# Cross-attention and mixture of experts: four shared pairs among the last attention steps, normed rows kept in DRAM

## The edit

The number of shared pairs that run ahead of the experts goes from two to four, and their work is written between the instructions of the last attention steps. The transposed normalised rows that the gate needs are stored to DRAM by each attention step and loaded again for the shared expert, in place of normalising and transposing them a second time. The shared weights are loaded and split in attention steps 3 and 4, into tiles that are free by then. The routed output bias comes by a broadcast DMA, the shared output bias by a bias matmul in each pair. The last three pairs' gate exponentials are made by POOL's power operation, outside the routing chain. At the end the second routed result is weighted and added by POOL for all pairs, ordered by a table, and pairs 10 to 15 are combined before their shared result is added. Other tiles are laid over tiles that have died. The core of the diff:

```diff
-    EARLY = 2
-    LAST = 3
+    POOL_MADE, TABLE_LINKS = 27, 10
+    EARLY = 4
+    LATE = 3
+    PRE = 10
+    TAIL = PAIRS - 1
...
+    normed = nc.dram_tensor("normed", (PAIRS, P, KC * BR), f32, kind="Internal").ap()
+    normed_t = normed.rearrange("q p c -> p q c")
...
+        cxT = xg[:].rearrange("p j a c -> p (j a c)")[:, 0:2 * KC * BR].rearrange("p (j f) -> p j f", j=2)
...
+        combined = {8: (0, 1), 9: (2, 10), 10: (3, 11), 11: (4, 12), 12: (5, 13), 13: (6, 14), 14: (7, 15),
+                    15: (8,), 16: (9,)}
...
+                if s.r is None and s.offset == TAIL:
+                    sp.wait_ge(S["cT_ps"], PAIRS)
+                    load_normed(0)
+                    load_normed(1)
+                if (s - 2).of(PAIRS):
+                    store_normed(s - 2)
+
+            def store_normed(q):
+                sp.wait_ge(S["xn2T_sb"], q.v + 1)
+                sp.dma_start(normed_t[:, bass.ds(q.v, 1), :], xn2T[:].rearrange("p (a k) c -> p a (k c)", a=1))\
+                    .then_inc(S["normed_stored"], 16)
+
+            def load_normed(q):
+                sp.dma_start(cxT[:, q % 2], normed[q]).then_inc(c_loaded[q % 2], 16)
...
+            sp.dma_start(y_bias[:], rb2.rearrange("(a e) c -> a e c", a=1).broadcast_to((P, E, C)))\
+                .then_inc(S["y_bias_loaded"], 16)
...
+            scatter(At(PAIRS - 4), 0, 2)
+            inverse_deviations(At(PAIRS))
+            scatter(At(PAIRS - 4), 2, 4)
+            scatter(At(PAIRS - 3), 0, 2)
+            inverse_deviations(At(PAIRS + 1))
+            scatter(At(PAIRS - 3), 2, 4)
+            scatter(At(PAIRS - 2), 0, 4)
+            scatter(At(PAIRS - 1), 0, 4)
+
+
+            pool.wait_ge(S["late_glog_done"], LATE)
+            nc.gpsimd.tensor_tensor(late_gexp[:], e_base[:], late_glog[:], ALU.pow).then_inc(S["late_gexp_done"], 1)
...
-                    nc.gpsimd.tensor_tensor(y1, y1, weights.broadcast_to((P, 2, C)), ALU.mult)\
-                        .then_inc(S["c_weighted"], 1)
-                    wait_apart(pool, S["c_weighted"], q.v + 1)
-                    if q.of(PAIRS, EARLY):
-
-                        nc.gpsimd.tensor_tensor(y1, y1, shared_bias[:].unsqueeze(1).broadcast_to((P, 2, C)), ALU.add)\
...
+            for n, q in enumerate(y_order):
+                weights = keep[:, q, 4:8].rearrange("p (t k) -> p t k", k=TOPK)[:, :, 1:2].broadcast_to((P, 2, C))
+                pool.wait_ge(y_loaded[q], 16)
+                nc.gpsimd.tensor_tensor(yg_of(q, 1), yg_of(q, 1), weights, ALU.mult).then_inc(S["c_weighted"], 1)
+                pool.wait_ge(S["c_weighted"], n + 1)
+                pool.wait_ge(S["c_added"], n + 1)
+                nc.gpsimd.tensor_tensor(yg_of(q, 0), yg_of(q, 0), yg_of(q, 1), ALU.add).then_inc(S["c_out"], 1)
...
+            prob_transposed(At(PAIRS - 1))
             act.wait_ge(S["hidden_bias_loaded"], 16)
             nc.scalar.preload_act_table(ACT.Silu)
-            steps_early(shared_step)
-
-
-            for i in range(2):
-                act.wait_ge(scattered[i], 16 * 2 * TOPK * PAIRS // 2)
-            for e in range(E):
-                act.wait_ge(S["h_bias_ps"], e + 1)
-                copy(h_bias[:, e], bias_bank(e)[:]).then_inc(S["h_bias_sb"], 1)
+            y_high(At(PAIRS - 1))
+            c_gate(0, 0)
+            normalised(At(PAIRS - 2))
+            c_gate(0, 1)
+            normalised_transposed(At(PAIRS - 2))
+            tag(At(PAIRS - 2))
+            c_hidden_high(0, 0)
+            c_high(2)
+            c_hidden_high(0, 1)
+            normalised(At(PAIRS - 1))
+            c_gate(1, 0)
+            c_gate(1, 1)
+            normalised_transposed(At(PAIRS - 1))
+            tag(At(PAIRS - 1))
+            c_hidden_high(1, 0)
+            c_gate(2, 0)
+            c_hidden_high(1, 1)
+            c_gate(2, 1)
+            c_high(3)
+            act.wait_ge(S["pad_rows_known"], 1)
+            for e in range(SP_PADS, E):
+                pad(act, e)
+            c_hidden_high(2, 0)
+            c_hidden_high(2, 1)
+
+
+            act.wait_ge(S["z_ps"], PAIRS)
+            act.wait_ge(S["gate_ps"], PAIRS)
+            act.wait_ge(S["normed_stored"], 16 * PAIRS)
+            act.wait_ge(scattered[0], 16 * 2 * TOPK * (PAIRS // 2 - 1))
+            keep_h_bias(0, 4)
+            c_gate(3, 0)
+            c_gate(3, 1)
+            act.wait_ge(scattered[1], 16 * 2 * TOPK * (PAIRS // 2 - 1))
+            keep_h_bias(4, 5)
+            c_hidden_high(3, 0)
+            c_hidden_high(3, 1)
+            act.wait_ge(scattered[0], 16 * 2 * TOPK * PAIRS // 2)
+            keep_h_bias(5, 6)
+            act.wait_ge(scattered[1], 16 * 2 * TOPK * PAIRS // 2)
+            keep_h_bias(6, E)
...
+                slots(q - 2)
+                w = E * KC - 1
+                dve.wait_ge(S["w_hi"], E * KC)
+                nc.vector.tensor_tensor(rw1l[:, w, :], wstage[:, w % 2, 0:2 * F], rw1h[:, w, :], ALU.subtract)
+                c_hidden(0, 0)
+                dve.wait_ge(S["z_ps"], PAIRS)
+                nc.vector.tensor_tensor(two(xs, At(q)), B_Z[:].rearrange("p (t c) -> p t c", t=2), xr[q % 4][:],
+                                        ALU.add).then_inc(S["x2_done"], 1)
+                dve.wait_ge(S["x2_done"], PAIRS)
+                for t in range(2):
+                    last = nc.vector.bn_stats(bn2[:, q % 2, t, :], xs[:, 2 * q + t, :])
+                last.then_inc(S["bn2_done"], 1)
+                dve.wait_ge(S["bn2_done"], PAIRS)
+                for t in range(2):
+                    last = nc.vector.bn_aggr(mv[:, q % 2, 2 + t, :], bn2[:, q % 2, t, :])
+                last.then_inc(S["mv2_done"], 1)
+                c_hidden(0, 1)
+                top(q - 1, lambda: statistics_kept(q))
+                c_low(2)
+                slots(q - 1)
+                c_hidden_low(0)
+                c_hidden(1, 0)
+                c_hidden(1, 1)
+                nc.vector.tensor_tensor(rw2l[:, w, :], wstage[:, w % 2, 2 * F:2 * F + C], rw2h[:, w, :], ALU.subtract)\
+                    .then_inc(S["w_lo"], 1)
+                top(q)
+                c_hidden_low(1)
+                slots(q)
...
+                if PRE <= s - 2:
+                    q = s - 2
+                    dve.wait_ge(S["c_y_ps"], q + 1)
+                    dve.wait_ge(S["c_out"], y_order.index(q) + 1)
+                    nc.vector.tensor_tensor(yg_of(q, 0), C_Y[q % 2][:].rearrange("p (t c) -> p t c", t=2), yg_of(q, 0),
+                                            ALU.add).then_inc(S["c_final"], 1)
...
+                for q in combined.get(s, ()):
+                    dve.wait_ge(y_loaded[q], 16)
+                    if q < PRE:
+                        dve.wait_ge(S["c_base"], q + 1)
+                    for t in range(2):
+                        y0 = yg_of(q, 0)[:, t, :]
+                        last = nc.vector.scalar_tensor_tensor(y0, y0, keep[:, q, 4 + 2 * t:5 + 2 * t], xs[:, 2 * q + t, :],
+                                                              ALU.mult, ALU.add)
+                    last.then_inc(S["c_added"], 1)
...
+            last = At(PAIRS - 1)
+            prob_transposes(last)
+            pe.wait_ge(S["shared_lo"], KC + 1)
+            c_hidden(0, 0, 1)
+            values(last)
+            places(last - 2)
+            c_hidden(0, 1, 4)
+            project(last)
+            normalised_transposes(last - 1)
+            pe.wait_ge(S["y_lo"], PAIRS)
+            c_hidden(1, 0, 1)
+            gate(last - 1)
+            c_hidden(1, 1, 4)
+            places(last - 1)
+            c_hidden(2, 0, 1)
+            normalised_transposes(last)
+            c_hidden(2, 1, 2)
+            gate(last)
+            c_hidden(2, 2, 4)
+            places(last)
+            pe.wait_ge(S["x2_done"], PAIRS)
+            c_result(0)
+            c_hidden(3, 0, 4)
+            pe.wait_ge(S["counts_added"], PAIRS)
+            c_result(1)
+            h_biases(0, 6)
+            c_result(2)
+            h_biases(6, E)
+            c_result(3)
...
-                if (s + 1).of(hi, lo):
-                    q = s + 1
-                    pe.wait_ge(S["c_xn"], q.v + 1)
-                    wait(pe, S["c_lo"], q.v)
-                    transposes(C_XT, cxn[:, q.mod(2)]).then_inc(S["c_T_ps"], 1)
...
-            pe.wait_ge(S["shared_lo"], KC)
-            steps_early(shared_step, end=EARLY)
-            pe.wait_ge(c_hid[1], EARLY)
-            h_biases(0, 4)
-            pe.wait_ge(S["c_lo"], EARLY)
-            y_biases(0, 2)
-            steps_early(shared_step, EARLY)
-            h_biases(4, E)
-            pe.wait_ge(S["c_base"], EARLY)
-            y_biases(2, 4)
-            pe.wait_ge(S["y_bias_sb"], 3)
-            mm(y_bias_banks[2][:, 0:C], sel[:, E, :], bias[:, 2 * F:2 * F + C], True, True)\
-                .then_inc(S["y_bias_ps"], 1)
...
+            def c_result(q):
+                pe.wait_ge(S["c_hid_lo"], q + 1)
+                wait(pe, S["c_base"], min(q, PRE) - 1)
```

(190 more changed lines are left out.)

496 lines of the change are left out of this document (225 added, 271 removed).

## The computation

```python
def attention(m_q, m_kv, Wq, Wk, Wv, Wp, bp):        # m_q = layernorm(x), m_kv = ctx
    q, k, v = m_q @ Wq, m_kv @ Wk, m_kv @ Wv
    attn = softmax(einsum('bnc,bmc->bnm', q, k) * SCALE)
    y = einsum('bnm,bmc->bnc', attn, v)
    y = swapaxes(y, 1, 2).reshape(B, N, C)
    return y @ Wp + bp

def ffn(x, gate_w, gate_b, sw1, sb1, sw2, sb2, rw1, rb1, rw2, rb2):   # x = layernorm(x)
    shared = swiglu(x @ sw1 + sb1) @ sw2 + sb2       # swiglu(h): a, b = split(h); silu(a) * b
    probs = softmax(x @ gate_w + gate_b)
    cw = the two largest of probs, at their experts, else 0
    out_e = swiglu(x @ rw1[e] + rb1[e]) @ rw2[e] + rb2[e]
    return shared + sum over e of out_e * cw[:, e]

x = x + attention(layernorm(x), ctx, ...)
x = x + ffn(layernorm(x), ...)
```

## Where the time went without the edit

| what | before |
|---|---|
| median of three runs | 468.87 us |
| profiled execution, its own time | 469.28 us |
| span of its trace | 467.7 us |
| TensorE (PE) busy | 427.2 us, 91% |
| VectorE (DVE) busy | 358.9 us, 77% |
| ScalarE (ACT) busy | 258.7 us, 55% |
| GpSimd (POOL) busy | 274.6 us, 59% |
| mean granted TensorE clock | 0.953 of full speed |

### Its profile

The page is one execution under the profiler, slowest core; times in us unless marked ns, Lnnn a source line. Parts: engine busy times, 40 slices in busy tenths (PEclk is TensorE's granted clock), DMA queues, the critical chain, the costliest instruction groups (busy, mean ns, idle before and its releaser), DMA issues.

```text
span 467.7 us, 11891 instructions
## 1 busy us (share of the span) xinstructions
PE 427.2 (91%) x3093; PEld 394.3 (84%) x3094; DVE 358.9 (77%) x1029; ACT 258.7 (55%) x616; POOL 274.6 (59%) x321
## 2 busy tenths in 40 slices
PE   5789999999999748899999999999999979899982
PEld 4779999999999738588888888898888879889971
DVE  2777888888887658578778777787777736999997
ACT  2657777777777454444554444444454456556540
POOL 4711556466566574006666666666666673997871
PEclk9989999999999757899999999999999998999995
DMA  7323455455547425123333333233233115455433
GB/s 238 103 78 115 126 171 169 161 169 152 174 125 193 136 78 168 52 69 92 106 117 94 99 115 101 90 113 112 90 111 112 49 69 200 170 190 175 161 97 112
DMA packets 43562, 59.08 MB, mean 126 GB/s; under 512 B 6069, under 2 KB 32703, under 8 KB 43528
## 3 DMA queue, kind: packets, MB, share of 16 engines
q1 hardware_dynamic: 36904, 40.51, 28.8%
q0 software_dynamic: 6624, 18.16, 11.2%
HBM read 34.45 MB, written 24.20 MB: 125 GB/s over the span
## 4 chain that ended last, share of the span: by engine, by line
PE 80%; DVE 10%; issue 3%; POOL 2%; ACT 2%; DMA 1%; DVEq 0%; SPq 0%; POOLq 0%; ACTq 0%
PE bank L1061 66%; PE bank L1087 13%; DVE hidl L968 3%; DVE yg L956 2%; POOL sel L487 1%; PE bank L1096 1%; DVE hid L947 1%; DMA wstage<-in_L_xattn_Wk 1%; POOL rstd L522 0%; ACT xg L697 0%; ACT xn L647 0%; ACT xgh L600 0%; DVE xgl L939 0%; DVE xs L933 0%; POOL sel L485 0%
## 5 line engine op out<-in xcount | busy, mean ns | idle before, releaser
L556 POOL TENSOR_TENSOR yb<-yb,y_bias 128x256 f32<-128x256 f32 x72 | 51.6, 735 | 67.2 <-ACT yb L600 67.2
L561 POOL DMA_INDIRECT routed<-yb,dest_ring x72 | 70.2, 975 | 17.5 <-issue 11.8
L537 POOL DMA_INDIRECT sorted_x<-xn,slot_ring x64 | 63.4, 991 | 18.0 <-issue 17.7
L739 ACT ACTIVATE hb<-hb 128x256 f32<-128x256 f32 x72 | 29.7, 413 | 76.7 <-DVE hb L1032 76.7
L1061 PE MATMUL bank<-rw1h,xgl 128*128 x144 | 60.4, 420 | 1.3 <-DVE xgl L1020 1.1
L1032 DVE TENSOR_TENSOR hb<-bank,h_bias 128x512 f32<-128x512 f32 x72 | 49.6, 691 | 14.3 <-PE bank L1061 11.8
L1061 PE MATMUL bank<-rw1l,xgh 128*128 x144 | 57.5, 399 | 0.0
L1061 PE MATMUL bank<-rw1h,xgh 128*128 x144 | 57.4, 399 | 0.0
L1061 PE MATMUL bank<-rw2h,hidl 128*128 x144 | 43.3, 300 | 0.4 <-issue 0.4
L1061 PE MATMUL bank<-rw2l,hidh 128*128 x144 | 40.2, 279 | 0.0
L1061 PE MATMUL bank<-rw2h,hidh 128*128 x144 | 40.2, 279 | 0.0
(11 more groups left out here) (194 smaller groups left out, 1444.2 us busy)
## 6 DMA issues: line engine op xcount, KB each, us to landing
xg<-sorted_x SPq DMA_DIRECT2D x72, 129.0 KB, 2.1
yg<-routed SPq DMA_DIRECT2D x16, 512.0 KB, 3.7
xr<-in_x SPq DMA_DIRECT2D x16, 256.0 KB, 2.7
cx<-in_ctx SPq DMA_DIRECT2D x16, 256.0 KB, 2.9
wstage<-in_L_ffn_rw SPq DMA_DIRECT2D x16, 256.0 KB, 2.8
out<-yg SPq DMA_DIRECT2D x16, 256.0 KB, 2.2
wstage<-in_L_ffn_rw SPq DMA_DIRECT2D x16, 128.0 KB, 2.7
sorted_x<-pad_rows SPq DMA_DIRECT2D x14, 129.0 KB, 3.0
```

Source lines behind the costliest of these rows:

```text
L537: nc.gpsimd.indirect_dma_start(out=sorted_x, out_offset=bass.IndirectOffsetOnAxis(ap=slot_ring[:, q.mod(2), n:n + 1], axis=0), in_=xn2[:, ...
L556: nc.gpsimd.tensor_tensor(yb[:, j.mod(2), a, :], yb[:, j.mod(2), a, :], row_of(y_bias, experts[a]), ALU.add).then_inc(S["yb_biased"], 1)
L561: nc.gpsimd.indirect_dma_start(out=routed, out_offset=bass.IndirectOffsetOnAxis(ap=dest_ring[:, j.mod(4), a:a + 1], axis=0), in_=yb[:, j.m ...
L739: nc.scalar.activation(hb[:, a, 0:F], hb[:, a, 0:F], ACT.Silu).then_inc(gated[a], 1)
```

## A guess before measuring

The routing chain was taken to bound the seam between attention and experts, VectorE the shared stage. Savings of 6 us there, 2 at the other seam and 10 in the shared stage sum to 18: 468.9 becomes 451 us, range 443 to 461.

## Timing with the edit

New time over old: 0.9845, so faster.

The changed kernel takes 462.18 us, the median of four runs (460.05 to 463.40), against 468.93 us of the kernel before in the same session: ratio 0.9845, 95% interval 0.9804 to 0.9887. It is faster by 6.75 us, where 18 were forecast, and lies above the upper end of the range, 461. The profiled execution took 462.69 us, with a span of 461.0.

A forecast was written before the change was run, and what follows sets the result against it.

The forecast's parts named there:

- 7.8 for two pairs: Shared stage after the experts: two pairs fewer, at 3.9 us of VectorE each, take off 7.8 us.
- 2 for three additions given to POOL: Shared stage: the three last additions going from VectorE to POOL take off about 2 us more, an estimate.
- 2 off the start of the stage: Seam into the shared stage: transposes and normalised rows leave the way, saving 2 us.
- three things cancel: Shared stage: POOL's fourteen fewer bias additions offset two combinations per step and four steps of idle VectorE, leaving 10 us.
- The first seam: Between attention and experts: hidden products of four pairs fill holes of the routing chain, their transposes drop; 6 us saved.
- the second seam: Between experts and shared stage: transposes and normalised rows leave the way into the shared stage; 2 us saved.
- the way to the other side: Both seam and shared stage: queued shared work delays routing and doubled combinations stall, ending at 474 us; slower given 0.04.
- the longer seam: Between attention and experts: in-order queues hold up the last pairs' routing, so four pairs' work lengthens it by 15 us.
- the doubled combinations: Shared stage: two combinations in one step stall it, part of the slower outcome ending at 474 us.

## Afterwards

### Why the prediction was right about the side and wrong about the size

**The main cause.** Of the 18 us forecast, 12 were to come behind the experts, from the last expert product to the end; there the change gave 1.8 (83.8 to 82.1 us), and that shortfall of 10 is nearly the whole error of 11 us. POOL took the gain in two ways: VectorE, which limits this stage, waits for POOL's operations, and the end of the program waits for POOL's queue. With POOL's weighting and additions cut to one of 256 columns, in one run each, the stage took 74.8 us in the kernel before and 59.3 in the changed one: a gain of 15.5 us. VectorE's waiting itself was not new. By its busy time with and without POOL's full work it was 19.7 us in the kernel before (74.2 and 54.5) and 22.8 in the changed one (66.6 and 43.8). In the kernel before, however, TensorE limits the stage as soon as VectorE is faster (fourteen pairs of 4.69 us), so that POOL's full work cost the stage only 9.0 us. The change took work off TensorE, and then it cost 22.8; that this equals the waiting is chance, as the end of the program is in it and some idle time is not.

**The sum, term by term.** For this stage the forecast took 9.8 us off VectorE's work (7.8 for two pairs, 2 for three additions given to POOL) and 2 off the start of the stage. Without the waiting VectorE's work did fall by 10.7 us (54.5 to 43.8). Against that the waiting grew by 3.1 us, VectorE's idle time up to its last operation by 1.1, and the end behind that operation by 4.8, so that 1.8 remain.

**How it happens.** VectorE's operations with both inputs in SBUF slow down while POOL weights and adds there. In the changed kernel the split of the hidden product (the subtraction that leaves its low part) takes 1023 ns in the mean, instead of 416 with POOL's work cut; the combination (the first routed result, weighted and added) 737 instead of 476; the split of the rows 844 instead of 682. Those with an input in PSUM do not slow down: the hidden product takes 475 and 478 ns. The Trainium skill says this on the page "SBUF — State Buffer", in the section "SBUF: two separate sides": a VectorE instruction with two SBUF inputs and a GpSimd instruction that reads SBUF exclude each other for a whole instruction, and whichever starts second waits. The runs agree with it: 1023 ns beside POOL's full work against 416 with one column.

**The step that failed.** The prediction let three things cancel: POOL's relief from fourteen bias additions against two combinations in one step and idle VectorE time ahead of them. They did not cancel: with eleven POOL operations fewer the waiting grew from 19.7 to 22.8 us, and the idle time grew too. In a step with two combinations POOL's additions wait for VectorE's combinations, and then run, each followed by the next weighting, beside the two splits of the hidden product, so that each split waits for one of them. And the split of the rows now reads SBUF instead of PSUM and joined the operations that wait (844 ns for 682). This is read from the timeline; combinations one to a step, or the split of the rows from PSUM, were not tried by themselves. Seven such steps of 7.43 us leave TensorE waiting, which needs 4.6 us for a pair. That the prices contain waiting could be read before: the prediction took a split at 788 ns, but ahead of POOL's first weighting the kernel before made one in 0.41 us, and beside POOL's operations two in 2.90 us:

```profile
392.01 0.41 DVE L968 TENSOR_TENSOR hidl<-hid,hidh 128x256 fp32r<-128x256 f32 x1
...
403.99 2.90 DVE L968 TENSOR_TENSOR hidl<-hid,hidh 128x256 fp32r<-128x256 f32 x2
```

**A second step that failed.** The prediction counted the move of the last three additions to POOL as 2 us saved, and put nothing against it. VectorE is rid of them (0.69 us each), but the end of the program waits for POOL's queue to drain, which ended 6.2 to 6.5 us after POOL's last operation in all seven profiles. In the kernel before that was hidden, since VectorE made the last three additions, up to 5 us behind POOL's last operation. In the changed kernel 7.4 us pass between VectorE's last operation and the end, where it was 2.6. With the last two additions back on VectorE the stage took 79.4 us instead of 82.1, though VectorE then ended 2.1 us later. One POOL operation of 0.1 us behind the end of the kernel before made that one 4.5 us slower.

**What was right.** The first seam was forecast to give 6 us and gave 5.5: the first expert product starts at 189.36 us instead of 194.82, and TensorE works through the routing chain at full clock where it had run at 0.50 of it. This is read from the two traces; the seam was not tried by itself. By the chain of waits, what holds the experts there now is SyncE's queue of pad rows and row loads. The fall of VectorE's work (9.8 us forecast, 7.8 of it for two pairs) was near only where POOL leaves it alone, 10.7 us; with POOL's work its busy time fell by 7.6. At the second seam the gap of TensorE is gone, as forecast (2 us), but in a stage that VectorE limits this gave nothing of its own. The expert stage between the two, which was not in the forecast, became 0.5 us longer (189.05 to 189.57 us). Of the way to the other side that the prediction named, the longer seam did not come; the doubled combinations, by the timeline, did hold up the stage.

**What was not it.** That VectorE idles while the first results are already there looked like a loss of 3 to 4 us. With all combinations one step earlier VectorE began them 6.7 us sooner and ended 1.6 us sooner, of which 0.8 come from an earlier last expert product. That kernel took 458.42 us, since POOL's last addition came 5.3 us earlier and the drain, which sets the end, with it.

### What to carry to other kernels

Before work is taken off a stage, look whether the engine that limits it waits for another: a group whose mean is about twice that of the same operation in a quiet stretch of the same trace (788 ns against 0.41 us in the kernel before) has a price that depends on its neighbours, and cannot be subtracted or added as a constant. Operations of VectorE with both inputs in SBUF and POOL's tensor operations belong in different stretches, and an input left in PSUM is worth keeping there. Let POOL finish some 4 us ahead of the last operation whose result is stored, since its drain runs behind its last operation (an estimate: a drain of some 6.3 us, less the 2.6 us that the last store takes to the end).

### What the runs showed of the hardware that was not expected

POOL's drain at the end of the program lasts 6.2 to 6.5 us beyond its last operation, whether that was an addition of 1.3 us (454.4 to 460.7 us) or a memset of 0.1 us (463.0 to 469.4 us). The price of POOL's work was also not in proportion to its amount: VectorE waited 22.8 us for 32 operations in the changed kernel and 19.7 us for 43 in the kernel before.
